# Projections reordered in a decoder kernel: row and input transposes placed between the products of the next batch, inversions in three parts, stores in five, end turns written out

## The chip, the cores and the metric

The kernel runs on one core of one Trainium2 chip. The metric is device time in microseconds (us), the median of three runs. TensorE (PE) does the matmuls and the transposes, ScalarE (ACT) and VectorE (DVE) empty PSUM, GpSimd (POOL) works on SBUF only, and SyncE (SP) issues every DMA of this kernel into one queue.

## The reference

A decoder layer over x of 8 batches x 512 rows x 512 features, in float32: cosformer self-attention, an MLP, cross attention with a context of the same shape, a quantized feed-forward layer, each with a residual and a layer norm. The change touches only the projections of the cross attention:

```
xn = layernorm(x);  ln = layernorm(latents)            # context rows, latent rows: 512 x 512 per batch
q  = ln @ W_q                                          # 512 x 512
kv = concatenate([xn @ W_kv, ln @ W_kv], axis=1)       # 1024 x 1024 per batch
k, v = kv[..., :512], kv[..., 512:]
q, k, v = to_heads(q), to_heads(k), to_heads(v)        # 8 heads of 64
qn = rmsnorm(q, q_gamma) * SCALE;  kn = rmsnorm(k, k_gamma)
```

The rms norm is per row and head, x / sqrt(mean(x * x)). Queries and keys are wanted transposed (features on partitions) by the phase that follows, values are wanted as they come.

## The kernel before

The program runs four phases one after the other: self-attention, MLP, projections, cross attention. Each phase is a block with an instruction stream per engine; a phase starts when the one before has ended on all engines and its stores have landed. The change is in the third, `projection_phase`.

Products are kept accurate by splitting both factors into a high and a low part: `three_products` issues low x high, high x low and high x high, so one 128 x 512 tile of output takes 4 contraction tiles x 3 = 12 matmuls of 512 columns. A batch has 20 such tiles: `r0` to `r3` (queries from latents), `r4` to `r7` (keys from latents), `r8` to `r11` (keys from context), `v0` to `v3` and `v4` to `v7` (values from latents and from context).

Around the products, for each batch:

- inputs: XL (latents) and XC (context) are loaded by SP, measured and scaled on DVE, turned on PE (4 transposes of 128 x 128 make one 128 x 512 fill; `l0` to `l3` and `c0` to `c3`), weighted by ACT into the two-slot buffer `t_f`, rounded to the high part by DVE (`highs`), and POOL subtracts to get the low part (`lows`).
- rows: ACT copies an `r` tile from PSUM to R and squares it into `sq`, which is the same two-slot buffer `t_f`; DVE sums the squares by head; when all 12 are there DVE takes the mean (L1328), POOL raises all 96 numbers per partition to the power -1/2 in one instruction (L1229), DVE multiplies the 12 rows (L1334), PE turns them (`rT0` to `rT11`), ACT and DVE write the high and low parts (L1278, L1343).
- values: ACT copies the high part out of PSUM (L1268), DVE takes the low part (L1316).

The order in a turn of the loop over 8 batches is the same on every engine: products r0 to r11, v0 to v7, then the 8 fills of input transposes for the next batch, then the 12 fills of row transposes of this batch. Products use PSUM banks 0 to 3 for `r` and 4 to 7 for `v`; transposes use all 8. `bank_of` and `count` follow from that list of fills: a fill waits until the one before in its bank was emptied. SP stores the values of a batch with one DMA of 4 MB, loads the inputs two batches ahead (the last turns load batches 0 and 1 again, unused), and after the last row transpose issues 8 DMAs for the high and low parts of queries and keys (6 MB), each from 64 partitions. At the end of the phase it waits for all of them (L1206).

Ahead of the loop, the inputs of batch 0 are loaded, normalized and turned, and the weights are loaded and split.

Of the kernel before, what the change touches and what calls it, by code (L numbers as in the profile page):

```python
# [62 lines left out]
def plus(a, b):  # L63
    return [p + q for p, q in zip(a, b)]
# [1009 lines left out]
def projection_phase(nc, sem, banks, x1_d, ctx_d, a, ident_d, q_d, k_d, v_d):  # L1074
# [6 lines left out]
    turned = [(f"l{f}", f) for f in range(FT)] + [(f"c{f}", 4 + f) for f in range(FT)]  # L1081
    fills = [(f"r{n}", n % 4) for n in range(N)] + [(f"v{n}", 4 + n % 4) for n in range(KT)]
    fills += turned + [(f"rT{j}", j % 8) for j in range(N)]
    full, free, start = banks
    bank_of, count, _, after = plan_banks(fills, plus(start, fills_of(range(8))))

    with ExitStack() as ctx:
# [13 lines left out]
        minus_half = sb("minus_half", [P, N * H2])  # L1101
# [38 lines left out]
        v_stored = sem("p_values_stored")  # L1140
        qk_stored = sem("p_q_and_k_stored")
# [25 lines left out]
        def k_rows(i, half, part):  # L1167
            k = k_d[bass.ds(i * H2 * P, H2 * P), :].rearrange("(f u s p) n -> p f u s n", u=2, s=2, p=D2)
            return k[:, :, half, part, :]

        def v_rows(i):
            return v_d[bass.ds(i * KV, KV), :].rearrange("(k p) n -> p k n", p=P)

        @block.sync
        def _(sp):
# [8 lines left out]
            sp.sem_inc(v_stored, 1)  # L1184
            sp.sem_inc(qk_stored, 1)
            sp.wait_ge(full[4 + FT - 1], start[4 + FT - 1] + 1)
            sp.dma_start(XL[:, :, :], rows(x1_d, 1)).then_inc(x_loaded, 16)
            sp.dma_start(XC[:, :, :], rows(ctx_d, 1)).then_inc(ctx_loaded, 16)
            with turns(nc, sp, 0, B) as i:
                n = f"v{KT - 1}"  # L1190
                sp.wait_ge(free[bank_of(n)], count(n, i) + 1)
                sp.dma_start(v_rows(i), V[:, :, :, :, :].rearrange("p k h s d -> p k (h s d)").bitcast(F32))\
                  .then_inc(v_stored, 16)
                n = f"c{FT - 1}"
                sp.wait_ge(full[bank_of(n)], count(n, i))
                sp.dma_start(XL[:, :, :], rows(x1_d, (i + 2) % B)).then_inc(x_loaded, 16)
                sp.dma_start(XC[:, :, :], rows(ctx_d, (i + 2) % B)).then_inc(ctx_loaded, 16)
                n = f"rT{N - 1}"
                sp.wait_ge(free[bank_of(n)], count(n, i) + 1)
                for half in range(2):  # L1200
                    u = slice(half * D2, (half + 1) * D2)
                    for part, (qT, kT) in enumerate(((qT_h, kT_h), (qT_l, kT_l))):
                        sp.dma_start(q_rows(i, half, part), qT[u, :, :].bitcast(F32)).then_inc(qk_stored, 16)
                        sp.dma_start(k_rows(i, half, part), kT[u, :, :].bitcast(F32)).then_inc(qk_stored, 16)
            sp.wait_ge(v_stored, 16 * B + 1)
            sp.wait_ge(qk_stored, 16 * 8 * B + 1)  # L1206
            sp.wait_ge(x_loaded, 16 * (B + 2))
            sp.wait_ge(ctx_loaded, 16 * (B + 2))

        @block.gpsimd  # L1210
        def _(pool):
# [4 lines left out]
            def lows(i):  # L1216
                for j, (hi, lo) in enumerate(((lT_h, lT_l), (cT_h, cT_l))):
                    for f in range(FT):
                        n = j * FT + f
                        pool.wait_ge(th_ready, i * 2 * FT + n + 1)  # L1220
                        pool.tensor_tensor(lo[:, f, :], t_f[:, n % 2, :], hi[:, f, :].bitcast(F32), ALU.subtract)\
                            .then_inc(tl_ready, 1)

            norm["power"](pool, 0)
            lows(0)
# [8 lines left out]
        def _(act):  # L1234
# [5 lines left out]
            def weigh_inputs(i, filled):  # L1240

                for n in range(2 * FT):
                    j, f = n // FT, n % FT
                    act.wait_ge(full[n], filled(n))
                    if n >= 2:
                        act.wait_ge(tl_ready, i * 2 * FT + n - 1)
# [779 lines left out]
```

## Time and profile before

| | |
|---|---|
| time, median of 3 runs (lowest to highest) | 3536.94 us (3535.9 to 3543.96) |
| profiled execution: its time, span of its core | 3541.89 us, 3540.1 us |
| TensorE clock granted, mean over the span | 0.933 |
| PE busy / DVE / ACT / POOL, share of the span | 85% / 54% / 47% / 41% |
| projection phase, first product to first instruction of the next phase | 1704.2 to 2382.7 us |

The profile is one execution of the kernel; the shares are means over four phases with different limits, so the rows below are taken from the projection phase alone, which is some 680 us of the span. The profiled execution's span is 1.8 us less than its own time, and that time is 4.95 us above the median of the three runs.

### The profile page before, as it was taken

Reading aid. Unit: us, or ns where it says so; the run is one execution under the profiler, and the core shown is the slowest. Engines: PE = TensorE matmul, PEld = TensorE weight load, DVE = VectorE, ACT = ScalarE, POOL = GpSimd, SP = SyncE. Lnnn points to the kernel's source line nnn. Section 1 sums busy time; section 2 is a strip of 40 time slices with the busy share of each in tenths; the row PEclk is TensorE's granted clock in tenths of the full one; section 3 lists DMA queues with packets and bytes.
Section 4 is the critical chain, followed back from the end, with each engine's and each line's share of the span. In section 5 each row is a group of like instructions: output and inputs, shape, how many; then the busy total and the mean of one; then the engine's idle time right before and its main releaser. Section 6 shows DMA issues by size and latency. Waiting matters only on the chain. (4 is left out here: it accounts for less than half of the span.)

```text
span 3540.1 us, 45614 instructions
## 1 busy us (share of the span) xinstructions
PE 2992.7 (85%) x14160; PEld 2408.6 (68%) x14160; DVE 1915.9 (54%) x3165; ACT 1650.4 (47%) x2895; POOL 1438.9 (41%) x1097
## 2 busy tenths in 40 slices
PE   4888889985699999996788888947988888988983
PEld 3677777774588888885666777735766766766772
DVE  3666666554222222222555655536788788787782
ACT  3666666664311111111334444426666566566561
POOL 1677667665233333331333333330234234234244
PEclk9999999997899999998888999978999999999996
DMA  3333333333201110111156566656444444444441
GB/s 103 79 103 104 94 103 89 92 90 109 86 36 36 36 36 36 36 36 60 37 165 174 164 163 161 164 163 155 128 112 123 120 112 123 117 114 119 117 116 35
DMA packets 217416, 358.11 MB, mean 101 GB/s; under 512 B 27386, under 2 KB 95490, under 8 KB 217363
## 3 DMA queue, kind: packets, MB, share of 16 engines
q1 hardware_dynamic: 217362, 357.45, 36.0%
q8 instruction: 27, 0.44, 0.1%
q14 instruction: 27, 0.21, 0.0%
HBM read 197.97 MB, written 109.07 MB: 87 GB/s over the span
## 5 line engine op out<-in xcount | busy, mean ns | idle before, releaser
L461 POOL TENSOR_TENSOR a_pT_l<-a_pT,a_pT_h 128x512 fp32r<-128x512 f32 (+1 forms) x384 | 419.1, 1122 | 220.8 <-ACT a_pT_h L556 220.8
L1749 ACT ACTIVATE c_pT_h<-c_ps 128x512 fp32r<-128x512 f32 x512 | 304.1, 597 | 250.1 <-PE c_ps L1912 234.8
L1810 DVE TENSOR_TENSOR c_pT_l<-c_ps,c_pT_h 128x512 fp32r<-128x512 f32 x512 | 339.8, 682 | 79.6 <-ACT c_pT_h L1749 78.7
L965 ACT ACTIVATE m_g_f<-m_bank,m_b 128x512 f32<-128x512 f32 x128 | 88.0, 688 | 571.2 <-PE m_bank L134 571.2
L1001 DVE CAST m_g_h<-m_g_f 128x512 fp32r<-128x512 f32 x128 | 70.5, 556 | 514.9 <-ACT m_g_f L965 514.9
L1804 DVE TENSOR_REDUCE c_nmax<-c_ps 128x1 f32<-128x1024 f32 x260 | 315.8, 1215 | 55.9 <-PE c_ps L1905 55.9
L919 POOL TENSOR_TENSOR m_g_l<-m_g_f,m_g_h 128x512 fp32r<-128x512 f32 x128 | 166.0, 1299 | 394.0 <-DVE m_g_h L1001 394.0
L1912 PE MATMUL c_ps<-c_ident,c_pr 128*128 128x128 f32 x2048 | 315.4, 278 | 12.4 <-DVE c_oT L1822 8.9
L1739 ACT ACTIVATE c_pr<-c_ps,c_nmax 128x1024 f32<-128x1024 f32 x260 | 289.8, 1115 | 55.5 <-DVE c_nmax L1804 54.1
L1912 PEld LDWEIGHTS c_ps<-c_ident,c_pr 128*128 128x128 f32 x2048 | 257.8, 143 | 82.6 <-DVE c_oT L1822 10.5
L1921 PE MATMUL c_ps<-c_pT_l,c_VS 128*128 128x512 f32 x512 | 233.1, 455 | 92.9 <-DVE c_pT_l L1810 75.1
L556 ACT ACTIVATE a_pT_h<-a_pT 128x512 fp32r<-128x512 f32 (+1 forms) x384 | 189.6, 552 | 207.4 <-PE a_bank L782 177.2
L654 DVE TENSOR_TENSOR a_pT<-a_bank,a_table 128x512 f32<-128x512 f32 (+3 forms) x512 | 214.2, 483 | 30.2 <-PE a_bank L767 13.0
L1229 POOL TENSOR_TENSOR p_rms<-p_rms,p_minus_half 128x96 f32<-128x96 f32 x8 | 125.4, 15675 | 219.7 <-DVE p_rms L1328 219.7
L1922 PE MATMUL c_ps<-c_pT_h,c_VS 128*128 128x512 f32 x512 | 205.5, 401 | 0.0
L132 PE MATMUL m_bank<-m_w_h,m_g_l 128*128 128x512 f32 x512 | 203.2, 397 | 2.7 <-POOL m_g_l L919 2.7
L132 PE MATMUL m_bank<-m_xT_h,m_w_l 128*128 128x512 f32 x512 | 202.7, 396 | 1.6 <-DVE m_xT_l L989 1.6
L134 PE MATMUL m_bank<-m_xT_h,m_w_h 128*128 128x512 f32 x512 | 202.6, 396 | 0.0
L133 PE MATMUL m_bank<-m_w_l,m_g_h 128*128 128x512 f32 x512 | 202.5, 396 | 0.0
L133 PE MATMUL m_bank<-m_xT_l,m_w_h 128*128 128x512 f32 x512 | 202.5, 396 | 0.0
L134 PE MATMUL m_bank<-m_w_h,m_g_h 128*128 128x512 f32 x512 | 202.3, 395 | 0.0
L1921 PEld LDWEIGHTS c_ps<-c_pT_l,c_VS 128*128 128x128 f32 x512 | 98.4, 192 | 148.7 <-DVE c_pT_l L1810 108.8
(238 smaller groups left out, 7478.5 us busy)
## 6 DMA issues: line engine op xcount, KB each, us to landing
c_KS<-k_halves SPq DMA_DIRECT2D x67, 512.0 KB
c_VS<-v_halves SPq DMA_DIRECT2D x66, 512.0 KB, 4.8
v_halves<-p_V SPq DMA_DIRECT2D x8, 4096.0 KB, 12.8
c_QS<-q_halves SPq DMA_DIRECT2D x67, 256.0 KB
c_KM<-k_halves SPq DMA_DIRECT2D x67, 256.0 KB
a_QS<-a_q_h SPq DMA_DIRECT2D x256, 64.0 KB, 2.0
a_KS<-a_k_h SPq DMA_DIRECT2D x256, 64.0 KB, 2.0
k_halves<-p_kT_h SPq DMA_DIRECT2D x16, 1024.0 KB, 12.5
```

Of the source, the lines that this page charges most:

```text
L132: pe.matmul(out, ll, rh, start=first, stop=False)
L133: pe.matmul(out, lh, rl, start=False, stop=False)
L134: return pe.matmul(out, lh, rh, start=False, stop=last)
L461: pool.tensor_tensor(pT_l[:, m % 2, piece(j)], pT[:, m % 2, piece(j)], pT_h[:, m % 2, piece(j)].bitcast(F32), ALU.subtract).then_inc(pl_re ...
L654: ins = dve.tensor_tensor(pT[:, m % 2, at:at + size], b[:, col:col + size], table[:, 0:size], ALU.mult)
L1739: act.activation(pr[:, m % 2, k, :], ps[:, b:b + 2, :].rearrange("p a k -> p (a k)"), ACT.Exp, bias=nmax[:, 0, at:at + 1], scale=-1.0, acc ...
L1749: act.activation(pT_h[:, (m * KT + k) % RING, :], bank[bank_of(n)], ACT.Copy).then_inc(ph_ready, 1)
L1804: dve.tensor_reduce(nmax[:, 0, at:at + 1], ps[:, b:b + 2, :].rearrange("p a k -> p (a k)"), AX, ALU.min)\
L1810: dve.tensor_tensor(pT_l[:, slot, :], bank[bank_of(n)], pT_h[:, slot, :].bitcast(F32), ALU.subtract)\
L1912: ins = pe.transpose(bank[b][:, t * P:(t + 1) * P], pr[:, m % 2, t, k * P:(k + 1) * P], ident[:, :])
L1921: pe.matmul(bank[7], v, pT_l[:, slot, :], start=k == 0, stop=False)
L1922: pe.matmul(bank[7], v, pT_h[:, slot, :], start=False, stop=k == KT - 1).then_inc(pv_done, 1)
```

## The change

All of it is in `projection_phase`. The order of a turn becomes: v0, c0, c1, v1, c2, c3, v2, rT0, rT1, v3, rT2, rT3, then r0 to r7 with one of rT4 to rT11 behind each, v4, l0, l1, v5, l2, l3, v6, v7, r8 to r11. Here `c` are the context transposes of this batch, `rT` the row transposes of the batch before, `l` the latent transposes of the next batch. Products take banks 0 to 3 in rotation, transposes banks 4 to 7. All five engines walk through this one list.

The mean and the power -1/2 are done in three parts of 4 rows (queries, keys of latents, keys of context), each of 32 numbers per partition: part 0 stands behind r6 on POOL, part 1 behind v6, part 2 behind v2 of the next turn. The multiplications of the rows are spread over r8 to r11 (rows 0 to 7) and r1, r2 of the next turn (rows 8 to 11); measuring and scaling of the inputs is spread over the turn too. The stores of a batch become five groups: values in two halves of 2 MB, queries (4 DMAs of 512 KB), keys of either side (4 DMAs of 512 KB each, rows of 512 numbers where they were of 1024). The first turn (no rows of an earlier batch) and the last (no latents ahead) are written out, the 6 between are a loop, and behind the last turn the 12 row transposes of batch 7 stand alone (`closing`). The unused loads at the end are gone. Ahead of the first turn only l0 to l3 are turned.

```diff
-    turned = [(f"l{f}", f) for f in range(FT)] + [(f"c{f}", 4 + f) for f in range(FT)]
-    fills = [(f"r{n}", n % 4) for n in range(N)] + [(f"v{n}", 4 + n % 4) for n in range(KT)]
...
+    def plan(earlier, ahead):
+
+        between = {("v", 0): [("c", 0), ("c", 1)], ("v", 1): [("c", 2), ("c", 3)]}
+        if earlier:
+            between[("v", 2)], between[("v", 3)] = [("rT", 0), ("rT", 1)], [("rT", 2), ("rT", 3)]
+            between.update({("r", n): [("rT", FT + n)] for n in range(2 * TT)})
+        if ahead:
+            between[("v", TT)], between[("v", TT + 1)] = [("l", 0), ("l", 1)], [("l", 2), ("l", 3)]
+        order = []
+        for what, tiles in (("v", range(TT)), ("r", range(2 * TT)), ("v", range(TT, KT)), ("r", range(2 * TT, N))):
+            for n in tiles:
+                order += [(what, n)] + between.get((what, n), [])
+        fills, products, turned = [], 0, 0
+        for what, n in order:
+            if what in "vr":
+                fills.append((f"{what}{n}", products % 4))
+                products += 1
+            else:
+                fills.append((f"{what}{n}", 4 + turned % 4))
+                turned += 1
+        uses = [(what, n) for what, n in order if what in "lcr"]
+        return order, fills, uses
...
+    closing = [(f"rT{j}", 4 + j % 4) for j in range(N)]
...
+            def turn(i, work):
+                order, bank_of, count, _ = work
+                for what, m in order:
+                    n = f"{what}{m}"
+                    if what == "c" and m == FT - 1 and work is not final:
+                        sp.wait_ge(full[bank_of(n)], count(n, i))
+                        sp.dma_start(XC[:, :, :], rows(ctx_d, i + 1)).then_inc(ctx_loaded, 16)
+                    elif what == "v" and m % TT == TT - 1:
+                        sp.wait_ge(free[bank_of(n)], count(n, i) + 1)
+                        half = m // TT
+                        sp.dma_start(v_rows(i, half), V[:, half * TT:(half + 1) * TT, :, :, :]
+                                     .rearrange("p k h s d -> p k (h s d)").bitcast(F32)).then_inc(v_stored[half], 16)
+                    elif what == "rT" and m == FT - 1:
+                        sp.wait_ge(free[bank_of(n)], count(n, i) + 1)
+                        store_queries(i - 1)
+                    elif what == "rT" and m % FT == FT - 1:
+                        sp.wait_ge(free[bank_of(n)], count(n, i) + 1)
+                        store_keys(i - 1, m // FT - 1)
+                    elif what == "l" and m == FT - 1:
+                        sp.wait_ge(full[bank_of(n)], count(n, i))
+                        sp.dma_start(XL[:, :, :], rows(x1_d, (i + 2) % B)).then_inc(x_loaded, 16)
+
+            turn(0, first)
+            with turns(nc, sp, 1, B - 1) as i:
+                turn(i, steady)
+            turn(B - 1, final)
...
+
+            def invert(part, i):
+                pool.wait_ge(rb_ready, i * PARTS + part + 1)
+                r = rms[:, part * TT:(part + 1) * TT, :].rearrange("p n h -> p (n h)")
...
+            def turn(i, work):
+                order, bank_of, count, _ = work
+                for what, m in order:
+                    if what in "lc":
+                        low(what, m, i + (what == "l"), buffer_of(work, what, m))
+                    elif (what, m) == ("v", 2) and work is not first:
+                        invert(2, i - 1)
+                    elif (what, m) == ("r", TT):
+                        if work is not final:
+                            norm["power"](pool, i + 1)
+                    elif (what, m) == ("r", TT + 2):
+                        invert(0, i)
+                    elif (what, m) == ("v", TT + 2):
+                        invert(1, i)
+
+            turn(0, first)
+            with turns(nc, pool, 1, B - 1) as i:
+                turn(i, steady)
+            turn(B - 1, final)
+            invert(2, B - 1)
...
+                def wait_for_buffer(what, m):
+
+                    at = uses.index((what, m))
+                    if at >= 2:
+                        kind, n = uses[at - 2]
+                        if kind == "r":
+                            act.wait_ge(ssq_ready, i * N + n + 1)
+                        else:
...
+            def normalize_row(n, i):
+                if n % TT == 0:
+                    dve.wait_ge(rms_ready, i * PARTS + n // TT + 1)
+                r = R[:, n, :].rearrange("p (h d) -> p h d", h=H2)
+                dve.tensor_tensor(r, r, rms[:, n, :].unsqueeze(2).to_broadcast([P, H2, D2]), ALU.mult).then_inc(rn_ready, 1)
...
+                    n = f"{what}{m}"
+                    b = bank_of(n)
+                    if what == "v":
+                        dve.wait_ge(vh_ready, i * KT + m + 1)
+                        dve.tensor_tensor(V[:, m, :, 1, :], bank[b][:, :].rearrange("p (h d) -> p h d", h=H2),
+                                          V[:, m, :, 0, :].bitcast(F32), ALU.subtract).then_inc(free[b], 1)
+                    elif what == "r":
+                        dve.wait_ge(sq_ready, i * N + m + 1)
+                        dve.tensor_reduce(ssq[:, m, :], sq[:, buffer_of(work, what, m), :].rearrange("p (h d) -> p h d", h=H2),
+                                          AX, ALU.add).then_inc(ssq_ready, 1)
+                        if m % TT == TT - 1:
+                            mean_square(m // TT, i)
+                    elif what == "rT":
+                        turned_low(m, b, i - 1)
+                    else:
+                        high(what, m, i + (what == "l"), b, count(n, i) + 1, buffer_of(work, what, m))
+                    if work is not final:
+                        for k in {("v", 0): (0, 1), ("v", 1): (2, 3), ("r", 0): (4, 5), ("r", 1): (6, 7)}.get((what, m), ()):
+                            measure(k, i + 1)
+                        if (what, m) == ("r", 2):
+                            norm["aggregate"](dve, i + 1)
+                        for k in {("r", 5): (0, 1), ("r", 6): (2, 3), ("v", 6): (4, 5), ("v", 7): (6, 7)}.get((what, m), ()):
+                            scale(k, i + 1)
+                    if work is not first:
+                        for k in {("r", 1): (8, 9), ("r", 2): (10, 11)}.get((what, m), ()):
+                            normalize_row(k, i - 1)
+                    for k in {("r", 8): (0, 1), ("r", 9): (2, 3), ("r", 10): (4, 5), ("r", 11): (6, 7)}.get((what, m), ()):
+                        normalize_row(k, i)
+
+            turn(0, first)
+            with turns(nc, dve, 1, B - 1) as i:
+                turn(i, steady)
+            turn(B - 1, final)
+            for n in range(2 * TT, N):
+                normalize_row(n, B - 1)
+            for j in range(N):
+                turned_low(j, bank_end(f"rT{j}"), B - 1)
 
...
+                    if what in "vr":
+                        pe.wait_ge(free[b], count(n, i))
...
+
+            turn(0, first)
+            with turns(nc, pe, 1, B - 1) as i:
+                turn(i, steady)
+            turn(B - 1, final)
+            for j in range(N):
+                n = f"rT{j}"
+                turn_rows(j, B - 1, bank_end(n), count_end(n, 0))
     return after
-
 
```

## Rows read from the trace of the kernel before

**Rows 1.** Windows: busy PE, PEld, DVE, ACT, POOL; granted clock, DMA share, GB/s.
```profile
1893.50:1927.00 33.50, 33.50 (x146) 26.89 (x145) 10.35 (x17) 10.36 (x17) 15.68 (x1) 1.00 0.28 61
...
1927.00:1950.30 23.30, 14.20 (x83) 11.09 (x81) 18.51 (x28) 13.55 (x21) 10.24 (x8) 0.78 0.72 268
...
1944.00:2024.00 80.00, 70.83 (x322) 56.28 (x320) 45.39 (x82) 33.37 (x55) 28.08 (x11) 0.93 0.59 159
```

**Rows 2.** Timeline of PE: start, duration, line, tile, count, idle before and releaser.
```profile
1704.19 0.79 PE L132 MATMUL p_bank<-p_wq_h,p_lT_l 128*128 128x512 f32 x1 [10.35 <-POOL p_lT_l L1221]
...
1705.21 0.63 PE L134 MATMUL p_bank<-p_wq_h,p_lT_h 128*128 128x512 f32 x1
1705.63 0.63 PE L132 MATMUL p_bank<-p_wq_h,p_lT_l 128*128 128x512 f32 x1
...
1893.57 0.40 PE L132 MATMUL p_bank<-p_wkv_h,p_cT_l 128*128 128x512 f32 x1
...
1926.94 0.39 PE L134 MATMUL p_bank<-p_wkv_h,p_cT_h 128*128 128x512 f32 x1
1927.17 1.91 PE L1356 MATMUL p_bank<-p_ident,p_XL 128*128 128x128 f32 x16
...
1941.56 1.12 PE L1391 MATMUL p_bank<-p_ident,p_R 128*128 128x128 f32 x4 [0.51 <-ACT p_t_f L1247]
...
1950.22 0.50 PE L132 MATMUL p_bank<-p_wq_h,p_lT_l 128*128 128x512 f32 x1 [1.52 <-DVE p_kT_l L1343]
```

**Rows 3.** Timeline of POOL: inversions of batches 0, 3 and 7 of 8.
```profile
1743.26 15.67 POOL L1229 TENSOR_TENSOR p_rms<-p_rms,p_minus_half 128x96 f32<-128x96 f32 x1 [26.52 <-DVE p_rms L1328]
...
1986.51 15.68 POOL L1229 TENSOR_TENSOR p_rms<-p_rms,p_minus_half 128x96 f32<-128x96 f32 x1 [26.94 <-DVE p_rms L1328]
...
2304.62 15.68 POOL L1229 TENSOR_TENSOR p_rms<-p_rms,p_minus_half 128x96 f32<-128x96 f32 x1 [26.94 <-DVE p_rms L1328]
```

**Rows 4.** Timelines of SP and POOL: last stores, first instruction of the next phase.
```profile
2349.60 0.64 SPq L1203 DMA_DIRECT2D q_halves<-p_qT_h  x1
...
2382.73 0.10 POOL L1660 MEMSET c_minus_half<- 128x4 f32 x1 [39.88 <-POOLq L1087]
```

**Rows 5.** Timeline of PE in cross attention: four transposes ahead of matmuls of 512 columns.
```profile
2908.83 0.60 PE L1912 MATMUL c_ps<-c_ident,c_pr 128*128 128x128 f32 x4
2909.18 0.48 PE L1902 MATMUL c_ps<-c_KM,c_QS 128*128 128x512 f32 x1
2909.50 0.39 PE L1903 MATMUL c_ps<-c_KM,c_QS 128*128 128x512 f32 x1
```

**Rows 6.** Waits in the MLP phase at the loop's back edge: us, times, longest.
```profile
PEld m_bank L132 <- issue: 5.7, 7, 0.8
```

**Rows 7.** Groups by line, one turn: the layer norm's power on POOL.
```profile
L117 POOL TENSOR_TENSOR p_p_norm_rstd<-p_p_norm_var_eps,p_p_norm_minus_half 128x8 f32<-128x8 f32 x1 | 1.6, 1641 | 12.4 <-DVE p_p_norm_var_eps L109 12.4
```

**Rows 8.** Windows as in Rows 1: value store with loads; query and key stores.
```profile
2332.00:2348.00 16.00, 9.14 (x40) 6.84 (x40) 12.49 (x16) 11.49 (x18) 8.69 (x7) 0.68 1.01 371
2350.00:2382.00 32.00, 0.00 (x0) 0.00 (x0) 0.00 (x0) 0.00 (x0) 0.00 (x0) 0.50 0.92 197
```

**Rows 9.** Timelines of ACT, then DVE, behind the last row product.
```profile
1984.13 0.60 ACT L1256 ACTIVATE p_R<-p_bank 128x512 f32<-128x512 f32 x1 [1.46 <-PE p_bank L134]
...
2002.22 1.90 DVE L1334 TENSOR_TENSOR p_R<-p_R,p_rms 128x512 f32<-128x512 f32 x3 [5.57 <-POOL p_rms L1229]
...
2023.31 2.71 DVE L1343 SCALAR_TENSOR_TENSOR p_qT_l<-p_bank,p_gamma,p_qT_h 128x512 fp32r<-128x512 f32 x4
```

**Rows 10.** Timeline of ACT in batch 0's turn, the loop's first pass.
```profile
1784.68 4.74 ACT L1278 ACTIVATE p_kT_h<-p_bank,p_gamma 128x512 fp32r<-128x512 f32 x8 [3.35 <-issue]
```

**Rows 11.** Timelines of DVE and POOL: a rounding beside a subtraction.
```profile
1936.65 1.07 DVE L1303 CAST p_lT_h<-p_t_f 128x512 fp32r<-128x512 f32 x1 [0.56 <-ACT p_t_f L1247]
...
1936.16 1.27 POOL L1221 TENSOR_TENSOR p_lT_l<-p_t_f,p_lT_h 128x512 fp32r<-128x512 f32 x1 [0.36 <-DVE p_lT_h L1303]
```

**Rows 12.** Tile p_XC: from DMA issue to landing, min, median, max.
```profile
DMA to landing us min/median/max: 7.9/17.0/17.8
```

More of the change, by code:

```diff
@@ L1080, in projection_phase @@
     SW = 1024
[L1081 to L1085 removed]
+    PARTS = 3
+    def plan(earlier, ahead):
[19 more added lines that the diff above has]
+        return order, fills, uses
@@ new lines, in planned @@
+    def planned(order, fills, uses, before, turn0):
+        bank_of, count, _, _ = plan_banks(fills, before)
+        return order, bank_of, lambda n, i: count(n, i - turn0), uses
+    first = planned(order0, fills0, uses0, before0, 0)
+    steady = planned(order1, fills1, uses1, before1, 1)
+    final = planned(order2, fills2, uses2, before2, B - 1)
+    bank_pre, count_pre, _, _ = plan_banks(opening, start)
+    bank_end, count_end, _, _ = plan_banks(closing, looped)
+    after = plus(looped, fills_of(b for _, b in closing))
@@ L1189, in _, with store_queries @@
[L1189 to L1199, printed above, removed]
+            def store_queries(i):
@@ L1210, in _ @@
+            sp.wait_ge(q_stored, 16 * 4 * B + 1)
+            for side in range(2):
+                sp.wait_ge(k_stored[side], 16 * 4 * B + 1)
+            sp.wait_ge(x_loaded, 16 * (B + 1))
+            sp.wait_ge(ctx_loaded, 16 * B)
         @block.gpsimd
@@ L1238, in _ @@
             act.wait_ge(loaded, 16 * len(consts))
[L1240 to L1246, printed above, removed]
-                    act.activation(t_f[:, n % 2, :], bank[n][:, :], ACT.Identity, bias=ln_b[:, j, f:f + 1],
-                                   scale=ln_g[:, j, f:f + 1]).then_inc(free[n], 1)
@@ L1307, in _ @@
+            for k in range(2 * TT):
+                measure(k, 0)
+            norm["aggregate"](dve, 0)
+            for k in range(2 * TT):
+                scale(k, 0)
             for s, (_, hi, lo) in enumerate(pieces):
@@ L1359, in _, with turn_input @@
-            turn_inputs(0, lambda n: start[n] + 1)
+            latents, context, wq, wkv = (lT_h, lT_l), (cT_h, cT_l), (wq_h, wq_l), (wkv_h, wkv_l)
+            def turn_input(what, f, i, b, emptied):
+                X, done = (XL, TT) if what == "l" else (XC, 2 * TT)
+                pe.wait_ge(free[b], emptied)
+                pe.wait_ge(xn_ready, i * 2 * TT + done)
+                for t in range(TT):
+                    ins = pe.transpose(bank[b][:, t * P:(t + 1) * P], X[:, t, f * P:(f + 1) * P], ident[:, :])
+                ins.then_inc(full[b], 1)
@@ new lines, in turn_rows @@
+            def turn_rows(j, i, b, emptied):
+                f, part = j % FT, j // FT
+                pe.wait_ge(free[b], emptied)
+                pe.wait_ge(rn_ready, i * N + part * TT + TT)
+                for t in range(TT):
+                    ins = pe.transpose(bank[b][:, t * P:(t + 1) * P], R[:, part * TT + t, f * P:(f + 1) * P], ident[:, :])
+                ins.then_inc(full[b], 1)
+            for f in range(FT):
+                n = f"l{f}"
+                turn_input("l", f, 0, bank_pre(n), count_pre(n, 0))
@@ L1393, in projection_phase @@
+            turn(0, first)
+            with turns(nc, pe, 1, B - 1) as i:
+                turn(i, steady)
+            turn(B - 1, final)
+            for j in range(N):
+                n = f"rT{j}"
+                turn_rows(j, B - 1, bank_end(n), count_end(n, 0))
     return after
```

295 lines of the change are left out of this document (146 added, 149 removed).

## The prediction

> **What bounds the kernel now.** I read the projection phase by windows, one engine's timeline at a time. The windows show two kinds of stretch in each of the 8 turns: while products run PE is busy all the time at clock 1.00; in the 23.3 us of transposes it is busy 14.2 us, its clock falls to a mean of 0.78, and the queue is 0.72 busy [rows 1]. The timeline says why. The products follow each other 0.2334 us apart ((1926.94 - 1893.57) / 143 intervals), so a turn's 240 matmuls are 56.0 us. The first 16 transposes behind them need 1.9 us; after that each group of four waits for ACT, whose turn comes after POOL's and DVE's in the two-slot buffer, and the next turn's first product waits for the last row to be emptied [rows 2]. From the inversion of batch 0 to that of batch 7 there are 7 turns of 80.2 us ((2304.62 - 1743.26) / 7) [rows 3]. So 24 us of a turn are no product, and no engine but PE is near full: DVE 45, ACT 33, POOL 28 of 80 us, DMA 0.59 x 80 = 47 us [rows 1]. The phase then ends with stores: from the first query store to the next phase's first instruction 33.1 us [rows 4].
>
> **The steady turn.** Nothing of the 240 matmuls goes; what is left is what 20 groups of four transposes add between them. The nearest rows are in cross attention: four transposes start at 2908.83, the matmul behind them at 2909.18, the next at 2909.50 [rows 5]. Of these 0.67 us one matmul's 0.23 is not the transposes', so a group costs 0.43 us; 20 cost 8.7. The loop's back edge is covered by a wait today; in the MLP phase, where PE is dense too, it leaves PE idle 5.7 / 7 = 0.8 us [rows 6]. Sum 56.0 + 8.7 + 0.8 = 65.5 us, if nobody keeps PE waiting. I go through the engines for that, with product k ending at 2.8 k plus 0.43 for each group ahead of it.
>
> POOL: 96 numbers take 15.68 us, 8 take 1.64 [rows 3, 7], so 0.16 per number, and a part of 32 takes 1.64 + 24 x 0.16 = 5.5 us. Three parts are 16.4, the turn's POOL work about 29 of 65. Part 2 follows the context's four low parts, done at about 14, and ends at 19.5; rows 8 and 9 are multiplied behind r1, at 24. Part 0 runs from 31 to 36, ahead of l0 (44). Part 1 follows the last latent low part (52) and ends at 58; rows 4 and 5 are due behind r10, at 63. All three fit.
>
> DVE is the tightest at r1 and r2, which carry a sum of squares 0.69, two measurements or the aggregate 1.0 to 1.2, two multiplications 1.26 and a low part 0.74: 3.9 and 3.7 us in slots of 3.2. It is behind by some 2 us there and ends row 11 at about 29 to 30.7; rT8, which needs it, is due on PE at 30.5. That is the narrowest place of the turn. Between 0 and 1.6 us could be lost there (1.6 is the layer norm's power, which falls beside rows 10 and 11 [rows 7]); I take 0.3, nearer to zero as only one of two orders of arrival costs anything.
>
> ACT has 33 us of work in 65. Its new wait is that for POOL's low part ahead of c2, c3, l2 and l3; queued behind it are the next product's copy and then DVE's work on it, and PE asks for that bank again four products later, so 0.
>
> SP and DMA: the work of a turn is 12 MB, 47 us, in 65. The value store with the loads ran at 371 GB/s, the query and key stores from 64 partitions at 197 [rows 8], through queries (rows of 2 KB) and keys (4 KB) alike, so I take halved key rows at the same rate. SP's order is: context load at 7, value half at 15, queries at 16 to 26, keys at 30 and at 42, latent load at 52, value half at 55. The next context load is queued behind a value half that has some 20 us; each store's buffer is rewritten most of a turn later. The context load has until 20 to land: 13 us, alone in the queue. Cost 0; what it costs when the cover goes is in a rival.
>
> Steady turn: 65.8 us.
>
> **First and last turn, closing.** The first product waits for the low part of the latents today as well, at 1704.2 [rows 2], so the start stays. The first turn is 56.0 + 8 x 0.43 plus the low clock of its start: 1743.26 - 1704.19 = 39.1 us to the inversion, against 1986.51 - 1950.22 = 36.3 [rows 2, 3], so 2.8; 62.2 us. Six turns are 394.8. The last has 16 groups: 56.0 + 6.9 + 0.8 + 0.3 = 64.0. Products end at 1704.2 + 521.0 = 2225.2.
>
> Then the closing chain, all exposed: 0.2 to ACT's copy, 2.4 from it to the inversion (1984.13 to 1986.51) [rows 3, 9], 5.5 for part 2, four multiplications at 0.6 (2.5), four low parts (2.7) [rows 9]: 13.3, and the first query store issues at 2238.5. Eight key and query low parts more run beside the stores, which move 6 MB as today and take the 33.1 us to the next phase [rows 4]: 2271.6. Before, that was 2382.7.
>
> **Written-out turns.** More code is fetched once. In the first pass of today's loop ACT stood 3.35 us with nothing to wait for [rows 10], beside a full queue; PE lost nothing in the same pass. Between 0 and 10 us (three such stalls); I take 2.
>
> **Sum.** 2382.7 - 2273.6 = 109 us less: the profiled execution would go from 3541.9 to 3433, and as its time is 5 us above the median of the runs shown, the median from 3536.9 to 3428.
>
> **A rule weighed.** A rounding on DVE that takes 1.07 us ended at 1937.72, 0.29 after POOL's subtraction of 1936.16 to 1937.43 [rows 11]: it seems to have been held until POOL was done. The Trainium skill (SBUF — State Buffer, section "SBUF: two separate sides") says that DVE and GpSimd share a pair of ports by exclusive lock for a whole instruction, where DVE runs in a two-port mode or reads two tensors from SBUF. The row agrees for the rounding; no row shows a multiplication of rows beside an inversion. By the rule the scaling behind v6 is held by part 1 until 58, and rows 10 and 11 by the layer norm's power; the sum with it would be 7 turns x 1.3 more, 9 us, since the scaling has slack until the next turn.
>
> **Rivals.**
> - *DVE falls late in each turn.* Place: rT8, which waits for rows 8 to 11, on PE; every product behind it slips. It happens if the context load lands late or DVE is held by POOL. For it: the load's median landing is 17 us today [rows 12]; then DVE would stand at r0 until 24.3 in place of 20, and rT8 some 3 to 5 us. Against: today's load is queued behind 4 MB of values, and the shortest landing is 7.9. Price 3 to 5 us x 7: 3449 to 3463.
> - *The queue becomes the bound.* If key rows of 2 KB took as long each as those of 4 KB did, 21 us of keys (4.2 MB at 197 GB/s) become 42, the turn's DMA work 68 us, 2 us above PE's turn, and the closing stores 21 us more: 3428 + 7 x 2 + 21 = 3463. Against it is the equal rate of query stores [rows 8].
> - *Slower: PE stays at the low clock.* At its lower level (1.2 GHz) matmuls lie 0.42 us apart [rows 2] where they lie 0.23 at 2.4. A turn would be 240 x 0.42 + 20 x 0.86 = 118 us, 52 more than my 65.8; eight such cost 420: 3848. It decides from 109 / 420 = 26% of PE's time at the low level. For it: the clock fell in each stretch of transposes today, to a mean of 0.78 [rows 1]. Against: in that stretch PE was idle 9 us, and the first 16 transposes ran 0.11 us apart, at the high level, before the first wait [rows 2]. The Trainium skill (TensorE: Matmul & The Clock Gate, section "Part 4: PE-mode transpose") says that transposes don't count as busy for the clock. By that rule a turn that mixes transposes into its products could lose the clock; no run here shows such a turn.
> - *No change:* would need 14 us of new waits in each turn; I find no place for that.
>
> **Chances.** The forecast as costed 0.75, DVE late 0.15, the queue 0.06, the low clock 0.03, no change 0.01. The forecast's own range: best 3428 - 0.3 x 7 - 0.8 x 7 - 2 = 3418; worst with 1.6 per turn and 10 for code 3428 + 9 + 8 = 3445. To hold 8 in 10 it reaches into the first two rivals: 3416 to 3455. A measurement of this kernel tells 0.3% (11 us) from no change. Faster 0.96, same 0.01, slower 0.03.
>
> **What would show it.** Right: first matmuls of value tiles 65 to 66 us apart, granted clock near 1.00 from the first turn to 2225, no idle of PE over 1 us between, inversions of 5.5 us, the first query store of the end some 13 us behind the last product, the next phase at about 2272. Wrong: PE waiting for a row multiplication ahead of rT8 (first rival); ACT waiting for a key store, DMA share near 1.00 (second); matmuls 0.42 us apart inside a turn (third).

## The result, and the profile after

| | before | after |
|---|---|---|
| median | 3539.76 us (3535.90 to 3543.96, 4 runs) | 3413.16 us (3406.69 to 3422.29, 4 runs) |
| profiled execution, its span | 3541.89, 3540.1 | 3418.98, 3417.1 |
| first product of the projection | 1704.19 | 1706.26 |
| last matmul of a product | 2324.20 | 2218.09 |
| first query store of the end | 2349.60 | 2231.80 |
| next phase's first instruction | 2382.73 | 2261.98 |

The ratio is 0.9644, 95% interval 0.9613 to 0.9675: 127 us faster where 109 were forecast, and 3 us below the range. In a later set of five runs the same kernel had 3415.61 (3409.60 to 3419.73). From the first product to the next phase I call it the phase: 678.5 us before, 555.7 after, 569.4 by the prediction's terms. In the two kernels that were profiled twice it repeats within 0.6 us, while the phases ahead of it shift its start by up to 14 us from run to run, so the experiments are compared by it first and by the times second. Of the 122.8 us that the phase is shorter, 108.2 lie between first and last product; 14.6 lie behind the last product (58.5 us before, 43.9 after). What the dropped unused loads have of these 14.6 was not tried.

Windows of the kernel after: all products of the phase, five steady turns, the closing stores. Columns as in [rows 1].

```profile
1706.20:2218.30 512.10, 512.04 (x2496) 419.97 (x2497) 325.14 (x598) 245.93 (x398) 216.93 (x90) 1.00 0.63 181
1771.00:2094.00 323.00, 323.00 (x1602) 265.48 (x1601) 217.66 (x406) 160.63 (x261) 143.76 (x60) 1.00 0.69 195
2231.00:2262.00 31.00, 4.42 (x28) 3.71 (x26) 6.27 (x10) 4.95 (x8) 0.02 (x1) 0.61 0.83 204
```

Where before PE was busy 14.2 of the 23.3 us behind a turn's products, at a mean clock of 0.78 [rows 1], it now has no idle time from the first product to the last. The granted clock is low at the start (a mean of 0.78 from 1706.26 to 1716, as before: 0.69 in its first 10 us) and 1.00, which is 2.4 GHz, from 1716 on. Its timeline shows both joints that the prediction priced, a group of four transposes and the change from one turn to the next:

```profile
1785.04 0.40 PE L134 MATMUL p_bank<-p_wq_h,p_lT_h 128*128 128x512 f32 x1
1785.28 0.60 PE L1527 MATMUL p_bank<-p_ident,p_R 128*128 128x128 f32 x4
1785.64 0.48 PE L132 MATMUL p_bank<-p_wq_h,p_lT_l 128*128 128x512 f32 x1
1785.95 0.39 PE L133 MATMUL p_bank<-p_wq_l,p_lT_h 128*128 128x512 f32 x1
...
1832.16 0.39 PE L134 MATMUL p_bank<-p_wkv_h,p_cT_h 128*128 128x512 f32 x1
1832.40 0.40 PE L132 MATMUL p_bank<-p_wkv_h,p_lT_l 128*128 128x512 f32 x1
1832.63 0.39 PE L133 MATMUL p_bank<-p_wkv_l,p_lT_h 128*128 128x512 f32 x1
```

From 1785.28 to 1785.95 lie one group and one matmul: 0.67 us, less 0.23, so 0.43 or 0.44 a group, as in cross attention [rows 5]. At 1832.40 the next turn's first product follows 0.24 us behind the last of this one: the back edge costs nothing. POOL's timeline has the three inversions where one stood [rows 3]:

```profile
1859.93 2.01 POOL L117 TENSOR_TENSOR p_p_norm_rstd<-p_p_norm_var_eps,p_p_norm_minus_half 128x8 f32<-128x8 f32 x1 [9.80 <-DVE p_p_norm_var_eps L109]
1862.60 5.43 POOL L1309 TENSOR_TENSOR p_rms<-p_rms,p_minus_half 128x32 f32<-128x32 f32 x1 [0.66 <-DVE p_rms L1446]
...
1884.25 5.43 POOL L1309 TENSOR_TENSOR p_rms<-p_rms,p_minus_half 128x32 f32<-128x32 f32 x1
...
1909.31 5.43 POOL L1309 TENSOR_TENSOR p_rms<-p_rms,p_minus_half 128x32 f32<-128x32 f32 x1
...
1927.22 5.43 POOL L1309 TENSOR_TENSOR p_rms<-p_rms,p_minus_half 128x32 f32<-128x32 f32 x1 [0.66 <-DVE p_rms L1446]
```

A steady turn is 64.62 us (1862.60 to 1927.22): 56.0 for the matmuls and 20 x 0.43. The end, on POOL and SP, answers to [rows 4]:

```profile
2220.80 5.80 POOL L1309 TENSOR_TENSOR p_rms<-p_rms,p_minus_half 128x32 f32<-128x32 f32 x1 [17.39 <-DVE p_rms L1446]
2261.98 0.10 POOL L1831 MEMSET c_minus_half<- 128x4 f32 x1 [35.38 <-POOLq L1129]
...
2231.80 0.60 SPq L1244 DMA_DIRECT2D q_halves<-p_qT_h  x1
```

### The profile page after: what moved, and what is told of

It is laid out like the page before. It is cut to its first block and busy times, and to the rows that moved or that the text cites. A ratio compares the mean times of both kernels' runs of the same rounds, so it can differ in the third digit from the quotient of the medians.

```text
span 3417.1 us, 45568 instructions
## 1 busy us (share of the span) xinstructions
PE 2942.9 (86%) x14128; PEld 2381.2 (70%) x14128; DVE 1893.3 (55%) x3147; ACT 1640.9 (48%) x2887; POOL 1435.6 (42%) x1104
## 5 line engine op out<-in xcount | busy, mean ns | idle before, releaser
L654 DVE TENSOR_TENSOR a_pT<-a_bank,a_table 128x512 f32<-128x512 f32 (+3 forms) x512 | 214.2, 482 | 30.2 <-PE a_bank L767 13.0
L1309 POOL TENSOR_TENSOR p_rms<-p_rms,p_minus_half 128x32 f32<-128x32 f32 x24 | 130.7, 5445 | 42.2 <-DVE p_rms L1446 42.2
```

What stands on the lines that cost most here:

```text
L654: ins = dve.tensor_tensor(pT[:, m % 2, at:at + size], b[:, col:col + size], table[:, 0:size], ALU.mult)
```

## The experiments

The theory after the result: TensorE alone bounds the new turn, the gain is the stretch of transposes less 8.6 us, and what the prediction added for back edge, DVE and code is zero. Each kernel below is an edit of one of the two; "phase" is as above, from one profile each.

**Inversions in three parts, nothing moved (of before).**

```diff
-                pool.wait_ge(rb_ready, i + 1)
-                pool.tensor_tensor(rms[:, :, :].rearrange("p n h -> p (n h)"), rms[:, :, :].rearrange("p n h -> p (n h)"),
-                                   minus_half[:, :], ALU.pow).then_inc(rms_ready, 1)
+                for part in range(3):
+                    pool.wait_ge(rb_ready, i * 3 + part + 1)
+                    r = rms[:, part * TT:(part + 1) * TT, :].rearrange("p n h -> p (n h)")
+                    pool.tensor_tensor(r, r, minus_half[:, :], ALU.pow).then_inc(rms_ready, 1)
...
```

(the mean on DVE is cut in three the same way)

> The kernel before, with the inversion of the row norms in three parts of 32 numbers instead of one of 96, and nothing else moved. Theory: the twelve multiplications then start behind the fourth value low part, at about 1917.5 instead of 1923.1 in the turn of rows 2, and end with the last value low part at about 1928.8 instead of 1932.8; everything behind shifts by 4.0 us in each of 8 turns, so about 32 us less than before (some 3508 us), and the other three quarters of the gain come from the transposes' new places. Rival, the gain is mostly the inversions': 80 us less or more. Rival, the inversion was hidden anyway: within 5 us of before.

3510.79 us, ratio to before 0.9921 (0.9898 to 0.9944); phase 651.3, 27 less. PE's timeline, from the end of one turn's products to the next turn:

```profile
1919.63 1.91 PE L1360 MATMUL p_bank<-p_ident,p_XL 128*128 128x128 f32 x16
...
1938.96 0.50 PE L132 MATMUL p_bank<-p_wq_h,p_lT_l 128*128 128x512 f32 x1 [1.64 <-DVE p_kT_l L1347]
```

19.3 us where [rows 2] have 23.05 (1927.17 to 1950.22): 3.7 less in this turn, 27 in all eight. As the theory had it, the inversions alone are under a quarter of the gain.

**Transposes in clumps.**

```diff
-        between = {("v", 0): [("c", 0), ("c", 1)], ("v", 1): [("c", 2), ("c", 3)]}
+        between = {("v", 1): [("c", f) for f in range(FT)]}
...
+            between[("v", 3)] = [("rT", j) for j in range(2 * TT)]
+            between[("r", 2 * TT - 1)] = [("rT", j) for j in range(2 * TT, N)]
...
+            between[("v", TT + 1)] = [("l", f) for f in range(FT)]
```

> The kernel after, with the same transposes between the same products but in four clumps (four of the context behind v1, eight of the rows behind v3, four of the rows behind r7, four of the latents behind v5) instead of one or two at a time. Theory (the four banks of the transposes are freed no faster than ScalarE and VectorE can empty them, some 0.74 us a bank, against 0.43 us to fill one): only the eight in a row wait, 2 to 3 us a turn in 7 turns, so 14 to 21 us more than after (some 3427 to 3434). Rival, only the order against the products counts and not the spreading: within 4 us of after. Rival, a stretch of transposes brings the clock down: over 40 us more than after, and a granted clock below 1.00 in the steady turns.

3429.01 us; phase 567.2, 11.5 more than after; a steady turn 66.0. Window of the five steady turns, then PE's waits from 1706 to 2215:

```profile
1771.00:2094.00 323.00, 319.50 (x1558) 260.53 (x1557) 218.62 (x395) 157.60 (x254) 144.09 (x60) 1.00 0.67 195
...
PE p_bank L1527 <- DVE p_qT_l L1440: 4.3, 8, 1.2
```

Only the eight in a row wait, and the clock holds. In the turn of 1843 they take 4.7 us (1843.22 to the next product at 1847.90) where 8 x 0.43 is 3.4. The price is 1.4 us a turn, not the 2 to 3 expected. So most of the gain needs only that transposes stand between products; taking them singly is worth the last tenth.

**Multiplications of rows 8 to 11 one product later.**

```diff
-                        for k in {("r", 1): (8, 9), ("r", 2): (10, 11)}.get((what, m), ()):
+                        for k in {("r", 2): (8, 9), ("r", 3): (10, 11)}.get((what, m), ()):
```

> The kernel after, with the multiplications of rows 8 to 11 one product later in VectorE's queue (behind the sums of rows 2 and 3 instead of 1 and 2). Theory: in the profile after they end 1.7 us before the transposes that need them; 3.2 us later they are 1.5 us late, TensorE waits there once in each of 7 turns, about 10 us more than after (some 3424). Rival, there is more room than the profile shows: within 3 us of after. Rival, everything behind in VectorE's queue is late too: over 20 us more.

3421.21 us; phase 561.2, 5.5 more; a turn 65.4. PE's waits:

```profile
PE p_bank L1527 <- DVE p_R L1452: 3.5, 7, 0.5
```

One wait in each of seven turns, at the place named, and 0.8 us more of turn each. Against the transposes ahead of them the multiplications end 2.3 us later, not the 3.2 of a product's slot, and the room was 1.7: some 0.6 us too late. The place is narrow, as the prediction had it; no other place was moved, so that it is the narrowest is not shown. PE waits for nothing else behind it.

**Steady turns written out.**

```diff
-            with turns(nc, pe, 1, B - 1) as i:
+            for i in range(1, B - 1):
```

(the same on each engine)

> The kernel after, with the six steady turns written out one behind the other instead of a loop. Theory, the loop's back edge is hidden behind the work that TensorE has queued: within 3 us of after. Rival, as the prediction had it, 0.8 us for each back edge: 4 to 5 us less. Rival, new code in each turn must be fetched, and the fetch is not hidden: 10 us more or over, with gaps on TensorE at the turns' starts.

3422.41 us; phase 565.3, 9.6 more. It is none of the three theories as it stood, and nearest to the last. From the third steady turn on, turns take the 64.6 us of the loop, so a back edge is worth nothing. Of the loss 7.6 us lie in the first steady turn and 1.1 in the second. ACT's timeline there, then PE's waits:

```profile
1784.14 0.60 ACT L1394 ACTIVATE p_R<-p_bank 128x512 f32<-128x512 f32 x1 [1.38 <-PE p_bank L134]
1792.49 0.63 ACT L1397 ACTIVATE p_t_f<-p_R 128x512 f32<-128x512 f32 x1 [7.76 <-issue]
...
PE p_bank L1527 <- DVE p_R L1452: 5.9, 1, 5.9
```

ACT stands 7.76 us with nothing to wait for, while the queue is full of query stores; DVE and rT8 are late behind it. That the gap is a fetch of ACT's new code held up by those stores fits, as a small transfer of the instruction queue lies in that stretch, but no run isolates it.

**Stores of queries and keys in one block, as before.**

```diff
-                    elif what == "rT" and m == FT - 1:
+                    elif what == "rT" and m == N - 1:
                         sp.wait_ge(free[bank_of(n)], count(n, i) + 1)
-                        store_queries(i - 1)
-                    elif what == "rT" and m % FT == FT - 1:
-                        sp.wait_ge(free[bank_of(n)], count(n, i) + 1)
-                        store_keys(i - 1, m // FT - 1)
+                        store_both(i - 1)
...
```

> The kernel after, with queries and keys stored as before: eight transfers at once, key rows of 4 KB, behind the last of the twelve row transposes. Theory: a steady turn stays at 64.6 us; at the end the first store starts 5.9 us later (eight low parts of 0.74 us more), and the stores then take the 33.1 us that they took before instead of 30.2: 8 to 9 us more than after (some 3422). Rival, the stores in parts save nothing: within 3 us of after. Rival, they also free the buffers in the steady turns: 3 us a turn or more, over 25 us more.

All eight transfers go at once, with key rows of 4 KB. 3471.89 us; phase 615.3, 59.6 more: the size of the second rival, though not its cause, and some seven times what the theory had. At the end it costs 10 us (first query store 20.2 us behind the last product where after has 13.5, then 33.3 to the next phase where after has 30.2); a steady turn takes 73.6 to 75.0. DVE's waits from 1771 to 2218, then SP's and PE's timelines in one turn:

```profile
DVE p_p_norm_stats L100 <- DMA p_XL<-x_rows: 63.2, 5, 12.9
...
1881.09 0.65 SPq L1244 DMA_DIRECT2D q_halves<-p_qT_h  x1
...
1894.95 2.45 SPq L1245 DMA_DIRECT2D k_halves<-p_kT_l  x1
1897.65 2.03 SPq L1264 DMA_DIRECT2D p_XL<-x_rows  x1
...
1923.71 2.26 PE L1513 MATMUL p_bank<-p_ident,p_R 128*128 128x128 f32 x8 [7.39 <-ACT p_t_f L1332]
```

The load of the next latents stands in SP's queue behind eight stores. DVE, which must measure these latents, waits 12.6 us for it in every turn. The roundings of the context stand behind that in DVE's order, POOL's low parts behind the roundings, and ACT's emptying of the banks of c2 and c3 behind POOL, as its buffer has two slots. PE wants these banks for rT2 and rT3 and waits 7.1 us a turn for them; behind the wait its clock is at a mean of 0.60 for 6.3 us.

**The same, with that load issued by ScalarE.**

```diff
+                        if what == "l" and m == FT - 1:
+                            act.dma_start(XL[:, :, :], rows(x1_d, (i + 2) % B)).then_inc(x_loaded, 16)
```

> The kernel with the late stores in one block, with one thing more: the load of the next latents is issued from ScalarE's queue instead of SP's, where it stood behind the block of eight stores. Theory, the 10 us a turn that the late stores cost are that place in the queue: the load lands 8 to 12 us behind its issue instead of 22, VectorE's wait for it goes from 63 us to under 15, and the time comes to some 3418 to 3435. Rival, the 16 engines are full and it does not matter from which queue the load comes: 3460 or over.

3429.83 us (3425.40 to 3455.74); phase 571.1, so 44 of the 60 us come back and DVE's wait for the latents is gone (16.3 us for the context are new). The DMA issues of 1771 to 2094, first this kernel's load (issue to landing in the last column), then that of the run above:

```profile
p_XL<-x_rows ACTq DMA_DIRECT2D x5, 1024.0 KB, 14.4
```

```profile
p_XL<-x_rows SPq DMA_DIRECT2D x4, 1024.0 KB, 21.9
```

The place in the queue was the cost: here the load is issued some 13 us earlier in the turn (at 1882.08; at 1897.65 in the run above). It landed later than the 8 to 12 us expected; the stores are under way beside it, but no run isolates that. Of the 15 us that remain 10 are at the end, behind the last product.

**Row transposes issued twice.**

```diff
-                for t in range(TT):
+                for t in list(range(TT)) * 2:
                     ins = pe.transpose(bank[b][:, t * P:(t + 1) * P], R[:, part * TT + t, f * P:(f + 1) * P], ident[:, :])
```

> The kernel after, with every group of four row transposes issued twice in a row into the same bank (the second writes the same numbers). Theory: TensorE bounds the turn and each group costs it 0.43 us, so the twelve more groups make a steady turn 5.2 us longer, 64.6 to 69.8, and seven turns 36 us: with up to 4 us at the end 36 to 41 us more than after (some 3451). Rival, TensorE has room in the turn and another engine or the queue bounds it: under 15 us more. Rival, the chip lowers its clock for the added transposes: over 60 us more.

3456.14 us; phase 593.4, 37.7 more; window and POOL's first part in two turns:

```profile
1771.00:2094.00 323.00, 323.00 (x1703) 269.57 (x1703) 204.17 (x380) 150.55 (x241) 132.02 (x55) 1.00 0.62 176
...
1879.37 5.43 POOL L1309 TENSOR_TENSOR p_rms<-p_rms,p_minus_half 128x32 f32<-128x32 f32 x1 [1.05 <-DVE p_rms L1446]
...
1949.43 5.43 POOL L1309 TENSOR_TENSOR p_rms<-p_rms,p_minus_half 128x32 f32<-128x32 f32 x1 [1.05 <-DVE p_rms L1446]
```

A turn of 70.06 us, 5.45 for twelve groups (0.45 each): each added transpose is paid in full, nothing else binds, and 32 groups a turn still leave the clock at 1.00. The Trainium skill (TensorE: Matmul & The Clock Gate, section "Part 4: PE-mode transpose") has transposes not count as busy for the clock; mixed this way into products they cost no clock here.

**The closing stretch.** Three edits of after: queries stored from all 128 partitions; VectorE's closing low parts of queries and first keys ahead of the last multiplications; the last turn reordered.

```diff
-                for half in range(2):
...
+                    q = q_d[bass.ds(i * H2 * D2, H2 * D2), part, :].rearrange("(f p) n -> p f n", p=P)
+                    sp.dma_start(q, qT[:, :, :].bitcast(F32)).then_inc(q_stored, 16)
```

> The kernel after, with each store of queries from all 128 partitions (two transfers a batch instead of four from 64). Theory: from 128 partitions 371 GB/s were moved, from 64 about 200, so the 2 MB of the last queries take 5.5 us instead of 10.5 in the closing stores, 5 us less than after (some 3408), and the steady turns stay at 64.6 us. Rival, the closing stores wait for the low parts and not for the queue: within 2 us of after.

```diff
+            for j in range(2 * FT):
+                turned_low(j, bank_end(f"rT{j}"), B - 1)
             for n in range(2 * TT, N):
                 normalize_row(n, B - 1)
-            for j in range(N):
+            for j in range(2 * FT, N):
```

> The kernel after, with VectorE's closing work in another order: the low parts of queries and first keys, which need nothing more, ahead of the multiplications of the last four rows, which wait for the last inversion. Theory (the closing stretch is a chain: the first store waits 9.6 us behind that inversion, and the stores then bound the end): the first query store 9 us earlier and everything behind with it, 9 us less than after (some 3404). Rival, the last keys' chain bounds the end: 4 us less or nothing.

```diff
+            between[("r", 2 * TT + 1)], between[("r", 2 * TT + 2)] = [("e", 0), ("e", 1)], [("e", 2), ("e", 3)]
+            between[("v", TT)], between[("v", TT + 1)] = [("e", 4), ("e", 5)], [("e", 6), ("e", 7)]
...
+        for what, tiles in [("v", range(TT)), ("r", range(2 * TT))] + (last if ahead else last[::-1]):
```

(`e` are row transposes of the last batch itself)

> The kernel after, with the last turn alone reordered: rows 8 to 11 ahead of the second four values, the row transposes of the last batch's queries and first keys between the last six products, and their stores there. Theory: the first closing store starts some 10 us ahead of the last product instead of 13.5 behind it, the 8 MB then keep the queue busy to some 25 us behind the last product instead of 43.7: 17 to 21 us less than after (some 3394). Rival, the stores beside the products slow what they share, or the inversions are late in the new order and TensorE waits: 10 us less or under.

Phases 551.8, 548.4 and 544.0, that is 3.9, 7.3 and 11.7 less than after, where 5, 9 and 17 to 21 were expected; times 3409.90, 3405.86 and 3401.89. Steady turns stay at 64.6 in all three. In the third the stretch behind the last product is as short as expected (24.7 us where after has 43.9), but the last product comes 7.5 us later. Eight groups of transposes that lay behind it now lie ahead of it (8 x 0.43 = 3.4 us, which the expectation left out), and PE waits for multiplications that I placed too late, 3.1 us of these ahead of the last product:

```profile
PE p_bank L1532 <- DVE p_R L1458: 5.8, 3, 2.7
```

**The best version:** reordered last turn, wide queries, these multiplications a place earlier.

> The kernel after, with the reordered last turn, the queries stored from 128 partitions, and the last turn's multiplications each a place earlier (TensorE waited 5.8 us for them in the run with the reordered last turn). Theory: the closing stretch is bound by the bytes of its stores from the first one on; from 544 us between first product and next phase in that run, 4 for the queries' rate and 2 for the earlier start come off: some 538, and a time of some 3396. Rival, the two gains are the same one (the queue is empty at times) : 542 to 545, some 3402.

3402.57 us, phase 540.3, PE's waits gone: between the theory (538) and its rival (542 to 545). The last product comes 3.6 us earlier than in the run before, the stretch behind it takes the same 24.6 us, so the gain of 3.7 us is PE's waits. The wide queries, worth 3.9 us in after, add nothing here that the profile shows; in that the rival was right. Timed again next to after on the same chip, with five rounds:

> The kernel after, unchanged, timed in more rounds and beside the next one. Theory, the phase itself is the same in each execution and shorter than predicted: 555.7 us within 1 from first product to next phase, steady turns of 64.61, and the spread of the times comes from the phases ahead (the first product lay between 1701 and 1715 us in the runs so far): a median of 3408 to 3418. Rival, the first profile caught a fast phase: steady turns at 65.2 or over, and a median of 3418 or more, inside the range predicted.

> The kernel with the reordered last turn, the queries from 128 partitions and the earlier multiplications, unchanged, beside the kernel after. Theory: the phase takes 540 us within 2, 15 less than after, and the time lies 12 to 18 us below after's. Rival, what the closing stretch gains is given back in the next phase, which starts earlier but waits for the same loads: 6 us or less below after.

After: 3415.61 us, ratio to before 0.9649 (0.9624 to 0.9675), phase 556.3, steady turns of 64.6 again. The new one: 3400.29, ratio 0.9612 (0.9585 to 0.9640), phase 540.6. The medians differ by 15.3 us, the phases by 15.7, though the intervals of the ratios overlap. From the next phase's start to the end the two profiles have 1147.9 and 1150.6 us; as this stretch lies between 1146 and 1157 over all runs, nothing is seen to be given back.

**And the keys from 128 partitions,** one transfer for each f:

```diff
+                    for f in range(FT):
+                        k = k_d[bass.ds((i * FT + f) * 4 * D2, 4 * D2), cols].rearrange("(u s p) n -> u p s n", u=2, s=2)
+                        sp.dma_start(k[:, :, part, :], kT[:, f, cols].bitcast(F32)).then_inc(k_stored[side], 16)
```

> The same, with the keys too from all 128 partitions (eight transfers of 256 KB for a half instead of four of 512 KB). Theory: the last 4 MB of keys go at 371 GB/s instead of 200 to 290, 3 to 6 us less than the run with the queries alone (some 3392), and the queue's mean share in the steady turns falls from 0.69 to under 0.60 at a steady turn of 64.6 us still. Rival, twice the transfers of half the size cost SP's queue what the partitions give: within 2 us of that run.

3786.54 us, 247 more than before, against both theories. A steady turn takes 111 us: the load of the latents waits behind these stores, and PE waits 44 us a turn for ACT, by the chain of the late stores. Window and SP's timeline while such keys are stored:

```profile
1906.00:1960.00 54.00, 47.02 (x230) 38.26 (x228) 24.05 (x39) 18.87 (x31) 14.60 (x6) 0.96 0.13 49
...
1915.64 20.29 SPq L1254 DMA_DIRECT2D k_halves<-p_kT_l  x4
```

49 GB/s at a DMA share of 0.13: as much as two engines of 16 (0.13 x 16 = 2.1). The target's outermost dimension has size 2 (u). The Trainium skill (DMA: Bandwidth & Descriptors, section "Why a DMA increments its semaphore by 16 and not by 1") says that a transfer uses as many engines, up to 16, as divide the slowest dimension of both sides; the row agrees.

## Why the prediction was right in kind and too high

The likeliest case came true: TensorE is never idle, and none of the rivals' waits shows. What failed is the size of terms in the sum, which came to 3428 us where 3413.16 were measured: first the 0.8 us a turn for the back edge, which is 0, then three smaller ones. Term by term, in the profiled executions (predicted, measured): first turn 62.2, 61.5; six steady turns 394.8, 387.7; last 64.0, 62.9; closing chain 13.3, 13.5; stores to the next phase 33.1, 30.2; code 2, 0. The sum is 569.4 against 555.7, 13.7 too much; the phase began 2.1 us later than before, and what lies behind it took 2.3 less.

- *"in the MLP phase, where PE is dense too, it leaves PE idle 5.7 / 7 = 0.8 us [rows 6]."* This step failed: it took a wait's line for the back edge without looking where the wait stands. The timelines of before (PE, then its weight loads, whose wait [rows 6] counts) have it inside the MLP turn, at the first product that needs POOL's low part. The MLP's own back edge lies 9 us ahead of it, at 1008.27 where the products of `xT` begin, 0.23 us behind the product before:

```profile
1008.04 0.39 PE L134 MATMUL m_bank<-m_w_h,m_g_h 128*128 128x512 f32 x1
1008.27 0.40 PE L132 MATMUL m_bank<-m_xT_h,m_w_l 128*128 128x512 f32 x1
...
1016.43 0.40 PE L134 MATMUL m_bank<-m_xT_h,m_w_h 128*128 128x512 f32 x1
1017.21 0.49 PE L132 MATMUL m_bank<-m_w_h,m_g_l 128*128 128x512 f32 x1 [0.38 <-POOL m_g_l L919]
...
1017.20 0.19 PEld L132 LDWEIGHTS m_bank<-m_w_h,m_g_l 128*128 128x128 f32 x1 [0.81 <-issue]
```

  The back edge is 0, by this, by the pitch at 1832.40 and by the turns written out. With seven turns that is 5.6 of the 13.7 us.
- *"I take 0.3"* for DVE at rT8: 0. The place is right, by the run with later multiplications; in after rows 8 to 11 are done at 1861.05, 28.7 us into the turn where 29 to 30.7 was costed, and rT8 starts at 1862.78, 1.7 us later. 2.1 us.
- *The closing stores "move 6 MB as today and take the 33.1 us"*: 30.2. Keys in halves go faster: between 2240 and 2260, where almost only they are stored, after moves 239 GB/s; before, queries and whole keys by turns went at 203 to 212 between 2360 and 2381. Stored as before, in the run with the stores in one block, they take 33.3. The prediction took "the same rate" and gave the range no lower end for it. 2.9 us.
- *Code "I take 2"*: nothing seen in after. The bound of 10 was no exaggeration, by the 7.76 us of the turns written out.
- *"Cost 0"* for SP's queue held, and its reason was the right one, that each load has nothing long ahead of it: the context load lands 5.0 us behind its issue (median), where it had 13. But the stores were costed as bytes only, while storing queries and keys in three groups instead of one block carries 60 us in this order. In one block DVE falls late as in the first rival, but through the load of the latents, and PE pays at rT2 and not at rT8: 10 us a turn, two to three times the 3 to 5 that the rival was priced at.
- *The rule weighed:* beside DVE's row multiplications it is POOL that takes longer, 2.01 us for its power against 1.64 [rows 7]; the scaling inside the inversion of 1884.25 to 1889.68 took its usual 0.5 us apiece; a rounding beside POOL's subtraction (1877.67 to 1878.96) is still long, 1.41 us at 1877.84 where the one at 1877.17 took 0.43. The 9 us by that rule did not come:

```profile
1859.76 1.29 DVE L1452 TENSOR_TENSOR p_R<-p_R,p_rms 128x512 f32<-128x512 f32 x2
...
1877.17 0.43 DVE L1433 CAST p_lT_h<-p_t_f 128x512 fp32r<-128x512 f32 x1
1877.84 1.41 DVE L1433 CAST p_lT_h<-p_t_f 128x512 fp32r<-128x512 f32 x1 [0.24 <-ACT p_t_f L1346]
...
1884.45 1.00 DVE L124 TENSOR_SCALAR p_XC<-p_XC,p_p_norm_mean_var,p_p_norm_rstd 128x512 f32<-128x512 f32 x2
```

- *The range* began at 3416 because its best case, 3418, took off only what had been added. A term taken over from before (the stores) has a lower side too, and four runs of one kernel lie 16 us apart.

## What to carry to other kernels

Work that only waits for other engines at the end of a loop turn belongs between the dense work of the next turn: what it then costs is its own issue time, here 0.43 us a group in place of some 1.2 (23.3 / 20). When such an order is made, look at the queues as at engines: a load that stands behind a block of stores can cost half the gain (60 of 123 us here), and either smaller stores or another queue gives it back. Before a wait from another phase is used as a price, look in the timeline at which instruction it stands.

## What the hardware showed that I had not expected

- Stores whose target begins with a dimension of 2 ran at 49 GB/s, with a DMA share of two engines in 16; though from all 128 partitions, they were four times slower than stores from 64 (197 GB/s, [rows 8]).
- Halves of keys, in rows of 2 KB, were stored at 239 GB/s, queries and whole keys by turns at 203 to 212; why was not tried.
- Where two row multiplications of DVE start just ahead of a power of POOL, the power takes 0.37 us longer, on 8 numbers (2.01 us, not 1.64) as on 32 (5.80, not 5.43, in the closing stretch, where the two start at 2220.63). It is no fixed price: beside two that start 4 us into the power (the clumped run, 1756.75) it takes 5.62.
